# Experts: rows split as rows, then turned by a DMA transposition per tile

## What was changed

The loaded rows are split as they lie: ScalarE and VectorE read xe in SBUF and write the high and the low part in row layout, two instructions each per tile, into `rows_` (four tiles deep). One DMA transposition per tile on SyncE's queue moves both parts, 128 x 1024 bf16, into `turned` (three tiles deep), which the up matmuls read. Eight tiles of loaded rows are kept instead of four. The transpositions on TensorE and their two PSUM banks go; the up chunks rotate through five banks; `s` is kept twice. SyncE's order within a tile is now the transposition of tile n+3, the store of tile n-1, the load of tile n+7; before it was the store of n and the load of n+4. The splits run three tiles ahead of the matmuls.

```diff
+    XE, XT, XR, XU = 8, 3, 4, 5
...
-        xe = sb("xe", [P, 4, NT, WIDE], F32)
-        xt_hi, xt_lo = sb("xt_hi", [P, 2, KC, N], BF16), sb("xt_lo", [P, 2, KC, N], BF16)
-        s = sb("s", [P, C, N], F32)
+        xe = sb("xe", [P, XE, NT, WIDE], F32)
+        rows_ = sb("rows", [P, XR, 2, KC, NT, P], BF16)
+        turned = sb("turned", [P, XT, 2, KC, N], BF16)
+        s = sb("s", [P, 2, C, N], F32)
...
-        ps_t = psum("ps_t", [P, 2, 512])
-        ps_ab = psum("ps_ab", [P, C, 512])
+        ps_ab = psum("ps_ab", [P, XU, 512])
         ps_y = psum("ps_y", [P, 2, 512])
...
-        e_ld = [sem(f"e_e_ld{i}") for i in range(4)]
+        e_ld = [sem(f"e_e_ld{i}") for i in range(XE)]
+        t_ld = [sem(f"e_t_ld{i}") for i in range(XT)]
         o_st = [sem(f"e_o_st{i}") for i in range(2)]
         ua = Signal(sem("e_ua"), "hi")
         uv = Signal(sem("e_uv"), "lo")
-        ue = Signal(sem("e_ue"), "xT")
...
+
+        def bank(b, c):
+
+            return (b.n * C + c) % XU
+
+        def bank_free(eng, b, c):
+
+            at = b.n * C + c - XU
+            if at >= 0:
+                mh.wait(eng, tiles[at // C], f"h{at % C}")
+
+        def turned_away(eng, b):
+
+            if b is not None:
+                eng.wait_ge(t_ld[b.n % XT], 16 * (b.n // XT + 1))
...
             def load(b):
                 at = sp.value_load(row[0:1, b.n:b.n + 1], min_val=0, max_val=E * ROOM + SPARE - ROWS)
-                if b.n >= 4:
-                    my.wait(sp, b.back(4), "y1")
-                sp.dma_start(xe[:, b.n % 4, :, :], block_of(at)).then_inc(e_ld[b.n % 4], 16)
+                if b.n >= XE:
+                    my.wait(sp, b.back(XE), "y1")
+                sp.dma_start(xe[:, b.n % XE, :, :], block_of(at)).then_inc(e_ld[b.n % XE], 16)
+
+            def turn(b):
+                uv.wait(sp, b, "lo")
+                me.wait(sp, b.back(XT), "up2")
+                nc.sync.dma_start_transpose(turned[:, b.n % XT, :, :, :].rearrange("p h k (t n) -> p (h k t) n", t=NT),
+                                            rows_[:, b.n % XR, :, :, :, :].rearrange("p h k t n -> p (h k t n)")).then_inc(t_ld[b.n % XT], 16)
 
             def store(b):
                 my.wait(sp, b, "y1")
                 sp.dma_start(back_rows[b.n * ROWS:(b.n + 1) * ROWS, :].rearrange("(t p) d -> p t d", p=P),
                              yo[:, b.par, :, :]).then_inc(o_st[b.par], 16)
 
-            for b in tiles[0:4]:
+            for b in tiles[0:XT]:
+                load(b)
+            for b in tiles[0:XT]:
+                turn(b)
+                load(tiles[b.n + XT])
+            for b in tiles[2 * XT:XE]:
                 load(b)
             for par in range(2):
                 sp.wait_ge(sh.s_slots[par], 16 * (B // 2))
             sp.dma_start(slot_i[:, :, :], slots.rearrange("b p k -> p b k")).then_inc(s_slot, 16)
             for b in tiles:
-                store(b)
-                if b.n + 4 < TILES:
-                    load(tiles[b.n + 4])
+                if b.n + XT < TILES:
+                    turn(tiles[b.n + XT])
+                if b.n:
+                    store(tiles[b.n - 1])
+                    if b.n - 1 + XE < TILES:
+                        load(tiles[b.n - 1 + XE])
                 if b.n == 0:
                     sp.wait_ge(sh.s_low, 6)
...
+            store(tiles[-1])
...
             def rows_high(b):
-                ue.wait(act, b, "xT")
-                me.wait(act, b.back(2), "up2")
-                nc.scalar.activation(xt_hi[:, b.par, :, :].rearrange("p k n -> p (k n)"), ps_t[:, b.par, :], ACT.Copy).then_inc(ua.sem, 1)
+                act.wait_ge(e_ld[b.n % XE], 16 * (b.n // XE + 1))
+                turned_away(act, b.back(XR))
+                for t in range(NT):
+                    last = nc.scalar.activation(rows_[:, b.n % XR, 0, :, t, :], xe[:, b.n % XE, t, 0:D].rearrange("p (k n) -> p k n", k=KC), ACT.Copy)
+                last.then_inc(ua.sem, 1)
 
             def silu(b, c, k):
                 me.wait(act, b, f"up{c}")
-                mh.wait(act, b.back(1), f"h{c}")
-                nc.scalar.activation(s[0:k, c, :], ps_ab[0:k, c, 0:N], ACT.Silu).then_inc(ma.sem, 1)
+                mh.wait(act, b.back(2), f"h{c}")
+                nc.scalar.activation(s[0:k, b.par, c, :], ps_ab[0:k, bank(b, c), 0:N], ACT.Silu).then_inc(ma.sem, 1)
...
             def results(b):
...
                     nc.scalar.activation(yo[:, b.par, t, :], ps_y[:, b.par, t * D:(t + 1) * D], ACT.Copy,
-                                         scale=xe[:, b.n % 4, t, D:D + 1]).then_inc(my.sem, 1)
-
-            rows_high(tiles[0])
-            rows_high(tiles[1])
+                                         scale=xe[:, b.n % XE, t, D:D + 1]).then_inc(my.sem, 1)
+
+            for b in tiles[0:3]:
+                rows_high(b)
             for b in tiles:
                 for c, _at, k in CH:
                     silu(b, c, k)
-                    if c == 0 and 0 < b.n < TILES - 1:
-                        rows_high(tiles[b.n + 1])
+                    if c == 0 and b.n + 3 < TILES:
+                        rows_high(tiles[b.n + 3])
...
                 ua.wait(dve, b, "hi")
-                me.wait(dve, b.back(2), "up2")
-                nc.vector.tensor_tensor(xt_lo[:, b.par, :, :].rearrange("p k n -> p (k n)"), ps_t[:, b.par, :],
-                                        xt_hi[:, b.par, :, :].rearrange("p k n -> p (k n)"), ALU.subtract).then_inc(uv.sem, 1)
+                for t in range(NT):
+                    last = nc.vector.tensor_tensor(rows_[:, b.n % XR, 1, :, t, :], xe[:, b.n % XE, t, 0:D].rearrange("p (k n) -> p k n", k=KC),
+                                                   rows_[:, b.n % XR, 0, :, t, :], ALU.subtract)
+                last.then_inc(uv.sem, 1)
...
             def hidden(b, c, k):
                 ma.wait(dve, b, f"silu{c}")
                 md.wait(dve, b.back(2), "down")
-                nc.vector.tensor_tensor(h[0:k, b.par, c, :], s[0:k, c, :], ps_ab[0:k, c, N:2 * N], ALU.mult).then_inc(mh.sem, 1)
+                nc.vector.tensor_tensor(h[0:k, b.par, c, :], s[0:k, b.par, c, :], ps_ab[0:k, bank(b, c), N:2 * N], ALU.mult).then_inc(mh.sem, 1)
...
-            rows_low(tiles[0])
-            rows_low(tiles[1])
+            for b in tiles[0:3]:
+                rows_low(b)
             for b in tiles:
                 for c, _at, k in CH:
                     hidden(b, c, k)
-                    if c == 0 and 0 < b.n < TILES - 1:
-                        rows_low(tiles[b.n + 1])
+                    if c == 0 and b.n + 3 < TILES:
+                        rows_low(tiles[b.n + 3])
                 if b.n == 4:
                     places_()
...
-            def turn(to, rows_):
-
-                for c in range(KC):
-                    for t in range(NT):
-                        last = nc.tensor.transpose(to[:, c * N + t * P:c * N + (t + 1) * P], rows_[:, t, c * P:(c + 1) * P], ident[:, :])
-                return last
...
-            def turn_tile(b):
-                pe.wait_ge(e_ld[b.n % 4], 16 * (b.n // 4 + 1))
-                ua.wait(pe, b.back(2), "hi")
-                uv.wait(pe, b.back(2), "lo")
-                turn(ps_t[:, b.par, :], xe[:, b.n % 4, :, :]).then_inc(ue.sem, 1)
-
             def up(b, c, at, k, e):
-                ua.wait(pe, b, "hi")
-                uv.wait(pe, b, "lo")
-                mh.wait(pe, b.back(1), f"h{c}")
+                turned_away(pe, b)
+                bank_free(pe, b, c)
                 for i, (hi, lo) in enumerate((w1, w3)):
-                    last = product(ps_ab[0:k, c, i * N:(i + 1) * N],
-                                   [(w[:, kc, bass.ds(e, 1), at:at + k].rearrange("p o k -> p (o k)"), x[:, b.par, kc, :])
-                                    for kc in range(KC) for w, x in ((hi, xt_hi), (hi, xt_lo), (lo, xt_hi))])
+                    last = product(ps_ab[0:k, bank(b, c), i * N:(i + 1) * N],
+                                   [(w[:, kc, bass.ds(e, 1), at:at + k].rearrange("p o k -> p (o k)"), turned[:, b.n % XT, part, kc, :])
+                                    for kc in range(KC) for w, part in ((hi, 0), (hi, 1), (lo, 0))])
                 last.then_inc(me.sem, 1)
...
-            turn_tile(tiles[0])
-            turn_tile(tiles[1])
             before = None
             for b in tiles:
                 e = pe.value_load(owner[0:1, b.n:b.n + 1], min_val=0, max_val=E - 1)
                 for c, at, k in CH:
                     up(b, c, at, k, e)
-                    if c == 0 and 0 < b.n < TILES - 1:
-                        turn_tile(tiles[b.n + 1])
```

More of the change, by code:

```diff
@@ L1772, in experts @@
         I32 = mybir.dt.int32
-        ident, bases, ends, tri, iota, starts, ones, seen = sh.ident, sh.bases, sh.ends, sh.tri, sh.iota, sh.starts, sh.ones, sh.seen
+        bases, ends, tri, iota, starts, ones, seen = sh.bases, sh.ends, sh.tri, sh.iota, sh.starts, sh.ones, sh.seen
         zeros, w1, w3 = sh.zeros, sh.w1, sh.w3
```

## The computation

```python
B, S, D = (4, 512, 256)
E, K = (8, 2)
H = 352
...
scores = jax.nn.softmax(xf @ w_router.T, axis=-1)
expert_weights, expert_indices = jax.lax.top_k(scores, K)
h = jax.nn.silu(jnp.einsum('td,edh->eth', xf, w1)) * jnp.einsum('td,edh->eth', xf, w3)
y = jnp.einsum('eth,ehd->etd', h, w2)
y_t = jnp.swapaxes(y, 0, 1)
sel = jnp.take_along_axis(y_t, expert_indices[:, :, None], axis=1)
out = jnp.sum(expert_weights[:, :, None] * sel, axis=1)
...
x = x + jnp.tanh(g_xattn[0]) * _L0_xattn_ref(_layernorm(x, axis=-1), ctx_1024, ...)
x = x + jnp.tanh(g_ffn[0]) * _L0_ffn_ref(_layernorm(x, axis=-1), ...)
x = x + jnp.tanh(g_xattn[1]) * _L1_xattn_ref(_layernorm(x, axis=-1), ctx_1024, ctx_1024, ...)
x = x + jnp.tanh(g_ffn[1]) * _L1_ffn_ref(_layernorm(x, axis=-1), ...)
```

## The kernel as it stood

| what | value |
|---|---|
| three runs | 1978.71, 1983.2, 1984.85 us |
| profiled execution, span | 1987.6 us |
| TensorE busy over the span | 1746.9 us, 88% |
| VectorE, ScalarE, GpSimd busy | 1466.4, 1418.6, 1006.9 us |
| turning matmuls of the experts, first and last start | 589.0 and 1033.8 us, 284 of them |
| results of the experts on ScalarE, last start | 1047.0 us |
| loads of tiles: issue to landing, min/median/max | 2.6/2.8/8.6 us |

### Profiler output for the unedited kernel

The page is one execution under the profiler, slowest core; times in us unless marked ns, Lnnn a source line. Parts: engine busy times, 40 slices in busy tenths (PEclk is TensorE's granted clock), DMA queues, the critical chain, the costliest instruction groups (busy, mean ns, idle before and its releaser), DMA issues. The chain is left out here.

```text
span 1987.6 us, 52512 instructions
## 1 busy us (share of the span) xinstructions
PE 1746.9 (88%) x16125; PEld 1469.8 (74%) x16125; DVE 1466.4 (74%) x4269; ACT 1418.6 (71%) x2753; POOL 1006.9 (51%) x1295
## 2 busy tenths in 40 slices
PE   4889999999729999999993999999999578888887
PEld 3667878787519998999992788888888366666666
DVE  4889999999434343333332999999998599999996
ACT  5888999999424443444442777777777499999998
POOL 3557888887523233322226676676662133333332
PEclk8899999999859999999996999999999799999999
DMA  5434343433234352222224455545552112212111
GB/s 173 155 111 146 117 128 110 132 109 95 81 97 143 93 83 85 89 84 89 89 78 92 102 125 113 122 110 121 116 119 68 54 49 64 63 63 63 63 58 54
DMA packets 190557, 194.16 MB, mean 98 GB/s; under 512 B 33184, under 2 KB 180128, under 8 KB 189408
## 3 DMA queue, kind: packets, MB, share of 16 engines
q1 hardware_dynamic: 165856, 157.88, 26.7%
q0 software_dynamic: 24576, 34.62, 8.5%
HBM read 118.13 MB, written 74.30 MB: 97 GB/s over the span
## 5 line engine op out<-in xcount | busy, mean ns | idle before, releaser
L1898 POOL TENSOR_TENSOR e_h_lo<-e_h 128x256 bf16<-128x256 f32 (+1 forms) x213 | 138.7, 652 | 334.3 <-DVE e_h L2012 334.3
L2012 DVE TENSOR_TENSOR e_h<-e_s,e_ps_ab 128x256 f32<-128x256 f32 (+1 forms) x213 | 89.3, 420 | 275.2 <-ACT e_s L1921 275.2
L2073 PE MATMUL e_ps_ab<-e_xt_hi,k_w_hi 128*128 128x256 bf16 (+1 forms) x852 | 233.3, 274 | 0.0
L2073 PE MATMUL e_ps_ab<-e_xt_hi,k_w_lo 128*128 128x256 bf16 (+1 forms) x852 | 233.0, 273 | 0.0
L2073 PE MATMUL e_ps_ab<-e_xt_lo,k_w_hi 128*128 128x256 bf16 (+1 forms) x852 | 233.0, 273 | 0.0
L1921 ACT ACTIVATE e_s<-e_ps_ab 128x256 f32<-128x256 f32 (+1 forms) x213 | 81.5, 383 | 148.3 <-PE e_ps_ab L2073 148.2
L2473 PE MATMUL f_ps_h<-f_qh,p_arena 128*128 128x256 bf16 x512 | 123.8, 281 | 35.1 <-DVE f_ql L2437 28.5
L1928 ACT ACTIVATE e_yo<-e_ps_y,e_xe 128x256 f32<-128x256 f32 x142 | 59.6, 471 | 112.7 <-PE e_ps_y L2073 112.7
L2473 PE MATMUL f_ps_h<-f_ql,p_arena 128*128 128x256 bf16 x512 | 122.9, 279 | 0.0
L2073 PE MATMUL e_ps_y<-e_w_hi,e_h 128*128 (+1 forms) x426 | 116.5, 273 | 0.0
L2073 PE MATMUL e_ps_y<-e_w_hi,e_h_lo 128*128 (+1 forms) x426 | 115.9, 272 | 0.0
(11 more groups left out here) (433 smaller groups left out, 6621.5 us busy)
## 6 DMA issues: line engine op xcount, KB each, us to landing
e_xe<-sent_rows SPq DMA_DIRECT2D x71, 272.0 KB, 2.8
back_rows<-e_yo SPq DMA_DIRECT2D x71, 256.0 KB, 2.1
x_rows<-a_x SPq DMA_DIRECT2D x64, 256.0 KB, 2.7
p_arena<-in_xT SPq DMA_DIRECT2D x32, 256.0 KB, 4.7
a_xa<-in_x SPq DMA_DIRECT2D x32, 256.0 KB, 4.8
a_xr<-in_x SPq DMA_DIRECT2D x32, 256.0 KB, 4.6
a_xa<-x_rows SPq DMA_DIRECT2D x32, 256.0 KB, 3.3
x_rows<-a_xa SPq DMA_DIRECT2D x32, 256.0 KB, 2.2
```

The source lines that it names most:

```text
L1898: nc.gpsimd.tensor_tensor(h_lo[0:k, b.par, c, :], h[0:k, b.par, c, :], h_hi[0:k, b.par, c, :], ALU.subtract).then_inc(mg.sem, 1)
L2012: nc.vector.tensor_tensor(h[0:k, b.par, c, :], s[0:k, c, :], ps_ab[0:k, c, N:2 * N], ALU.mult).then_inc(mh.sem, 1)
L2073: last = nc.tensor.matmul(to, left, right, start=(i == 0), stop=(i == len(terms) - 1))
```

## Timing with the edit

The kernel now needs 1.5% less time.

The kernel after the change takes 1952.03 us in the median of 4 runs (1951.47 to 1952.68), the kernel before 1983.17 us in the median of 4 (1978.71 to 1984.85). The ratio is 0.9848, 95% interval 0.9835 to 0.9861: 31.1 us less.

The account below looks back on a forecast made before the run. The prediction took TensorE as the limit over the experts' 71 tiles. From 1983 us it took 31 for the turns and added 4 for the first transposition, giving 1956, with imperfect overlap 1958 us; range 1948 to 2035.

Parts of the forecast that it names:

- The turns: Four f32 transpositions per tile on TensorE, 0.44 us a tile; removing them over 71 tiles was to save 31 us.
- A free ride for the transposition in the steady part: One 256 KB DMA transposition per tile on the queue was to fit the new 5.9 us period, only the first exposed.
- The start: At the start of the experts' tiles, the first up matmuls were to come about 4 us later, behind the first transposition.
- It waits for nothing but the first loads.: TensorE over the experts' 71 tiles: busy 100.00 us between 640 and 740 us, waiting only for the first loads.
- The splits: ScalarE and VectorE splitting 512 elements per tile in two instructions from SBUF: perhaps 0.3 us more each, engines half idle.
- The 2 us for imperfect overlap: A little added to the whole sum for imperfect overlap, taking it from 1956 to 1958 us.
- The strongest case for slower: Slow transposition or held sequencer makes the queue set 8 us per tile, adding 118 us, about 2101 us; slower 0.29.

## Looking back

### Why the prediction was right

The forecast was 1958 us, faster, from a range of 1948 to 2035; the measured time is 1952.03 us, a ratio of 0.9848 (0.9835 to 0.9861). The main cause is the one it named: behind its first loads TensorE was busy in the experts stage with one gap of 3.0 us, and the four f32 turns per tile stood in its line. With the turns put back on TensorE as unused work in 67 of 71 tiles, and everything else of the change kept, the kernel took 1983.15 us, as before the change (1983.03). By the trace the stage was 2.0 us shorter than before (472.4 against 474.4 us): 3.0 for the stall that went and 0.9 for two groups of turns in mid-stage that were not put back, less a start that was 1.9 us longer. The turns are the gain; nothing is left for the five banks and the order, and the depth's 3 us about pay for the longer start.

Term by term:

- **The turns, forecast as 71 x 0.44 = 31 us.** The mechanism and the price of one hold: the period fell from 6.34 to 5.91 us, 0.43 us. The count was a little high. Two of the 71 groups of turns stood ahead of the first up matmul, so 69 came off the run of tiles, the time from the first up matmul to the last result. With 67 put back that run was 29.5 us longer, 0.44 each, which makes 69 x 0.44 = 30.4 us.
- **A free ride for the transposition in the steady part.** It holds. The issue takes 1.26 us, the landing comes 3.1 us after it, and the three issues need 2.25 us of a period of 5.91. The kernel without the transposition, its up matmuls reading rows that were not turned, has the same run of tiles (422.2 against 421.9 us) and 1952.74 us in the median. The Trainium skill says of this in "Advanced Engine Details and Errata", section X-Bar Transpose (TRN2), that transposing DMAs are as fast as regular ones; the landing here, 3.1 us against 2.1 and 2.8 for plain transfers of that size, is near that, but the issue is three times as long (1.26 against 0.36 to 0.40 us).
- **The start, forecast as 4 us later.** Mis-sized: from the stage's first small matmul to the first up matmul it went from 19.1 to 21.8 us, 2.7 later. The transposition adds about 4.0 us there (17.8 us with it left out), but the two turns that stood there before, and their wait for a second load, are gone.
- **"It waits for nothing but the first loads."** This step failed. In the kernel before, TensorE waited 3.0 us for a load near 745 us that took 8.6 us to land instead of 2.8, behind a 64 KB store of `places` that took 13.3 us; the window that the prediction read, 640 to 740 us, ends just short of it. With eight loaded tiles alone in the kernel before, one load was still 8.0 us on its way, but the wait is gone and the run of tiles is 451.4 us instead of 455.3. Part of these 3.9 us is a granted clock that was higher in the first ten microseconds (0.84 against 0.79). So the depth brings some 3 us, which the sum did not have.
- **The splits, forecast as 0.3 us more on each engine.** ScalarE took 0.71 us per tile instead of 0.60, VectorE 1.12 instead of 0.69. Both are at half load, and behind the first tile TensorE waited for neither.
- **The 2 us for imperfect overlap** were not needed.

The terms as measured, 30.4 for the turns and 3.0 for the stall, less 2.7 at the start, give 30.7 us; the stage is 30.7 us shorter, and the medians differ by 31.1. The forecast came out 6 us too high for the missed stall (3.0), the start (1.3) and the allowance (2), with 0.6 the other way for the count of the turns.

The strongest case for slower, a queue that sets the pace at 8 us per tile, was far off. Even with two transpositions per tile the steady period stays at 5.90 us, at a DMA share of 0.86, and the time is 1960.23 us. Of the 8.2 us more than after the change, 6.2 lie in the first eight tiles, where large early loads share the queue: two waits of 0.73 and 3.01 us, and a granted clock of 0.85 for the ten microseconds behind the longer one. In those ten microseconds 79 matmuls started instead of the usual 94, about 1.6 us of work at the 0.11 us between two starts. What made the transpositions late there was not tried by itself.

### What to carry to other kernels

Work on the engine that never idles is worth its distance between starts, times its count: read the gap that it makes in the row of matmuls, then check that the replacement's issue and landing fit the new period, one for throughput and the other for depth. Look through the whole stage for waits, and not through one clean window: one late load can stall a shallow prefetch once, here with four tiles loaded ahead, behind a small store in many pieces, and more loaded tiles take that away. And put the removed work back as unused work, all else kept: one run tells what the other parts of a large change were worth.

### What the runs showed of the hardware

- A DMA transposition of 256 KB of bf16 within SBUF (128 x 1024) has an issue of 1.26 us on SyncE's queue, three times that of a plain transfer, and lands in 3.1 us. One per tile adds 0.23 to 0.24 to the DMA share (0.54 against 0.31, 0.67 against 0.43), though it moves no more bytes than the store does. It brings many small packets: the hardware queue went from 165,856 to 240,832, which is 1,056 for each of the 71, all under 512 B.
- VectorE's split took 0.69 us for 512 elements from PSUM and SBUF, also where GpSimd's operation ran beside it (901.61 to 902.30 and 901.46 to 902.07 in the kernel before). With both inputs in SBUF two instructions took 0.76 us alone (the first tile) and 1.12 us beside a GpSimd operation (903.87 to 904.48). The Trainium skill, "GPSIMD Engine Reference", section 1. Specifications, says that GpSimd's SBUF interfaces are shared with VectorE and contend with its instructions that have two SBUF inputs; these rows agree. No run here moved the one alone, and it costs nothing here.
- A 64 KB store in tiny pieces (`places`; some 4,000 packets under 512 B) took 13.3 us to land. The next load landed in 8.6 us instead of 2.8. In the kernel after, the issue of the next transposition took 5.80 us instead of 1.26. No run moved or left out this store.
